# Decoder layer on one core: rows of C through DRAM with a broadcasting transfer in place of a TensorE spread and a ScalarE copy

## The edit

Once a batch ScalarE copies the 32 plain rows of B and C out of PSUM into SBUF and issues a transfer of the 16 rows of C to a DRAM tensor. At each step ScalarE issues a load of one row (2 KB) from DRAM that writes it to all 128 partitions of one half of c_sb. The load stands ahead of the decays of the step's feed slot; from the third step on it waits until the weighing two steps back has read that half. GpSimd waits for the load instead of the copy. The C spread on TensorE with its wait for the feed, and the copy on ScalarE, are gone; the B spread waits for the feed before it. The PSUM slot of the projection is free when ScalarE has copied the rows (before: when VectorE had read it).

```diff
+    c_dram = nc.dram_tensor("c_scratch", (NS, S), fp32, kind="Internal").ap()
...
-            dtlow = sb("dtlow", [RANK, S])
+            low = sb("low", [2 * (NS + RANK), S])
+            dtlow, bc_rows = low[0:RANK, :], low[2 * RANK:2 * RANK + 2 * NS, :]
...
-            bc_read = signal("bc_read", 1, credit=True)
+            bc_read = signal("bc_read", 1)
...
-            c_spread = signal("c_spread", NS)
-            c_copied = signal("c_copied", NS, credit=True)
+            rows_ready = signal("rows_ready", 1, credit=True)
+            c_stored = signal("c_stored", 16)
+            c_loaded = [signal(f"c_loaded{k}", 16 * NS // 2) for k in range(2)]
...
-                        ("xp", 0, (bc_read, 1, 1)), ("wo", 1, (x1_ready, 2, 0)), ("dt", 0, (dt_evac, 1, 1)),
+                        ("xp", 0, (rows_ready, 1, 1)), ("wo", 1, (x1_ready, 2, 0)), ("dt", 0, (dt_evac, 1, 1)),
...
# TensorE, in a slot
                             if s == 0:
                                 pe.wait_ge(*bc_ready(i, 1))
-                            pe.wait_ge(*(c_copied(i, s) if s else c_copied.before(i, NS)))
+                            else:
+                                pe.wait_ge(*fed(i, s))
                             spread(s).then_inc(b_spread.sem, 1)
...
-                        if scanning:
-                            pe.wait_ge(*fed(i, s + 1))
-                            spread(NS + s).then_inc(c_spread.sem, 1)
...
# ScalarE
-                def c_copy(i, s):
-                    act.wait_ge(*c_spread(i, s + 1))
+                def store_rows(b):
+                    act.wait_ge(*rows_ready(b, 1))
+                    act.sem_inc(c_issued, 1)
+                    act.dma_start(c_dram, bc_rows[NS:2 * NS, :]).then_inc(c_stored.sem, 16)
+
+                def load_row(i, s):
+                    if s == 0:
+                        act.wait_ge(*c_stored(i, 16))
+                        act.wait_ge(*bc_ready(i, 1))
                     if s >= 2:
                         act.wait_ge(*weighed(i, s - 1))
-                    copy(c_sb[:, s % 2, :], BC[:, :]).then_inc(c_copied.sem, 1)
+                    act.sem_inc(c_issued, 1)
+                    act.dma_start(c_sb[:, s % 2, :], c_dram[s].partition_broadcast(P)).then_inc(c_loaded[s % 2].sem, 16)
...
-                        copy(dtlow[:, :], sc_slot("xp", 0)[6 * NS:6 * NS + RANK, 0, :]).then_inc(dtlow_ready.sem, 1)
+                        copy(dtlow, sc_slot("xp", 0)[6 * NS:6 * NS + RANK, 0, :]).then_inc(dtlow_ready.sem, 1)
+                        act.wait_ge(*bc_read(b, 1))
+                        copy(bc_rows, sc_slot("xp", 0)[0:2 * NS, 0, :]).then_inc(rows_ready.sem, 1)
+                        store_rows(b)
...
-                        if n - 1 in STEP_AT and STEP_AT[n - 1][1]:
-                            c_copy(i, STEP_AT[n - 1][0])
+                        if s >= 0 and not scanning:
+                            load_row(i, s)
                         if s >= 0:
                             decays(i, 2 * s + scanning)
...
# GpSimd, ahead of the weighing
-                        pool.wait_ge(*c_copied(i, s + 1))
+                        pool.wait_ge(*c_loaded[s % 2](i, 16 * (s // 2 + 1)))
```

More of the change, by code:

```diff
@@ L370, in decoder_kernel @@
             sum_issued = sem("sum_issued")
+            c_issued = sem("c_issued")
             a_step = sem("a_step")
@@ L669, in dt_proj @@
                         m = 2 * k + e
-                        last = mm(o[:, e, :], dtw_sb[:, m * P:(m + 1) * P], dtlow[:, :], start=True, stop=True)
+                        last = mm(o[:, e, :], dtw_sb[:, m * P:(m + 1) * P], dtlow, start=True, stop=True)
                     last.then_inc(dt_done.sem, 1)
@@ L800, in _ @@
                 for sig in (inp_evac, in_evac, xt_evac, ct_evac, dt_evac, kn_evac, v_evac, qn_evac, exp_done, pt_evac, inv_copied,
-                            c_copied, dtlow_ready):
+                            dtlow_ready, rows_ready):
                     sig.open(act)
@@ L1070, in _ @@
                 V.tensor_scalar(A[:, :, :], A[:, :, :], -1.0, None, ALU.mult)
-                for sig in (bc_read, qr_read, out_ready, x1_ready, yt_read, gated):
+                for sig in (qr_read, out_ready, x1_ready, yt_read, gated):
                     sig.open(dve)
```

## The program it belongs to

```python
x_dbl = jnp.einsum('bdl,ed->bel', x, x_proj_w)
dt_low, Bm, Cm = jnp.split(x_dbl, [dt_rank, dt_rank + d_state], axis=1)
dt = jnp.einsum('brl,dr->bdl', dt_low, dt_proj_w)
dt = jax.nn.softplus(dt + dt_proj_b[None, :, None])
A = -jnp.exp(A_log)
...
def step(state, inp):
    d, b, c, u = inp
    dA = jnp.exp(d[..., None] * A)
    state = state * dA + (d * u)[..., None] * b[:, None, :]
    y = jnp.einsum('bdn,bn->bd', state, c)
    return (state, y)
...
x = x + _L0_attn_ref(_layernorm(x, axis=-1), ...)
x = x + _L0_xattn_ref(ctx_1024, _layernorm(x, axis=-1), ...)
x = x + _L0_ffn_ref(_layernorm(x, axis=-1), ...)
```

## Where the time went without the edit

| | before |
|---|---|
| median of 3 runs | 1410.65 us (1409.53 to 1415.71) |
| the profiled execution's own time | 1411.76 us |
| its span | 1410.0 us |
| TensorE matmul busy (PE) | 1100.7 us, 78% |
| TensorE weight load busy (PEld) | 590.7 us, 42% |
| VectorE busy (DVE) | 1092.7 us, 77% |
| ScalarE busy (ACT) | 704.0 us, 50% |
| GpSimd busy (POOL) | 467.0 us, 33% |
| transfers of the kind software_dynamic, share of 16 DMA engines | 67.11 MB, 24.0% |
| transfers of the kind hardware_dynamic | 48.80 MB, 10.1% |

### One profiled run, no edit

One profiled execution on the slowest core, in us unless ns is written; L12 is line 12 of the kernel. 1 busy time (PEld: TensorE's weight loads), 2 busy tenths in 40 slices (PEclk: granted clock), 3 DMA queues, 4 the chain that ended last, 5 costly groups with the idle time before them and its releaser, 6 DMA issues. The chain is left out here.

```text
span 1410.0 us, 16742 instructions
## 1 busy us (share of the span) xinstructions
PE 1100.7 (78%) x5490; PEld 590.7 (42%) x5490; DVE 1092.7 (77%) x1214; ACT 704.0 (50%) x1479; POOL 467.0 (33%) x172
## 2 busy tenths in 40 slices
PE   5658886996887779778786986987882266899997
PEld 3225443543444434345453534544441233444443
DVE  4698888768988877797899679889889689734344
ACT  2367765426666642566665327776611133444443
POOL 0034444302444432044444203444466234311010
PEclk9589987997999989879998997998896578999999
DMA  8034444400844442054443503554540320112020
GB/s 288 1 74 88 100 98 86 109 0 12 183 86 86 91 83 75 10 134 98 97 98 76 165 0 79 128 112 90 102 119 0 133 116 0 32 59 89 0 89 30
DMA packets 35249, 116.93 MB, mean 83 GB/s; under 512 B 6352, under 2 KB 7120, under 8 KB 25952
## 3 DMA queue, kind: packets, MB, share of 16 engines
q0 software_dynamic: 9216, 67.11, 24.0%
q1 hardware_dynamic: 25952, 48.80, 10.1%
HBM read 36.21 MB, written 8.39 MB: 32 GB/s over the span
## 5 line engine op out<-in xcount | busy, mean ns | idle before, releaser
L1294 POOL TENSOR_TENSOR ring<-ring,c_sb 128x2048 f32<-128x2048 f32 x64 | 289.8, 4529 | 448.2 <-DVE ring L1061 398.9
L1061 DVE TENSOR_TENSOR_SCAN ring<-dA,ring 128x2048 f32<-128x2048 f32 x64 | 286.4, 4476 | 34.3 <-ACT dA L829 34.3
L556 PE MATMUL SC<-k_sb,queries 128*128 128x512 f32 (+3 forms) x512 | 200.8, 504 | 14.5 <-ACT queries L795 6.8
L593 PE MATMUL AV<-probsT,v_sb 128*64 128x128 f32 x1280 | 107.5, 300 | 112.0 <-DVE heads_out L1043 110.9
L817 ACT ACTIVATE probs<-SC,nmax 128x128 f32<-128x128 f32 (+3 forms) x256 | 132.2, 525 | 92.1 <-DVE nmax L1030 91.8
L829 ACT ACTIVATE dA<-dt,A 128x511 f32<-128x511 f32 x256 | 170.5, 721 | 5.4 <-DVE dA L1147 5.4
L1053 DVE TENSOR_TENSOR ring<-du,BC 128x2048 f32<-128x2048 f32 x64 | 145.4, 2272 | 15.6 <-DMA y<-ring 15.5
L795 ACT ACTIVATE probsT<-TR 128x512 f32<-128x512 f32 (+1 forms) x192 | 101.8, 530 | 94.9 <-PE TR L571 93.8
L1030 DVE TENSOR_REDUCE nmax<-SC 128x2 f32<-128x256 f32 (+3 forms) x128 | 104.6, 817 | 38.7 <-PE SC L558 38.0
L1496 DVE SCALAR_TENSOR_TENSOR hlo<-hid,hscale,hhi 128x512 f16<-128x512 f32 x64 | 67.9, 1069 | 84.5 <-ACT hhi L1555 84.5
L593 PEld LDWEIGHTS AV<-probsT,v_sb 128*64 128x64 f32 x1280 | 75.7, 146 | 136.4 <-issue 99.8
(11 more groups left out here) (189 smaller groups left out, 1846.0 us busy)
## 6 DMA issues: line engine op xcount, KB each, us to landing
y<-ring POOLq DMA_DIRECT2D x64, 1024.0 KB, 7.2
xn<-in_x SPq DMA_DIRECT2D x5, 1024.0 KB, 5.1
zn<-x_scratch SPq DMA_DIRECT2D x5, 1024.0 KB, 7.4
xs<-in_x SPq DMA_DIRECT2D x4, 1024.0 KB, 10.8
queries<-rot SPq DMA_DIRECT2D x64, 64.0 KB, 5.0
x_scratch<-xs SPq DMA_DIRECT2D x4, 1024.0 KB, 5.0
chunk<-in_w_blocks SPq DMA_DIRECT2D x4, 1024.0 KB, 9.9
xres<-x_scratch SPq DMA_DIRECT2D x4, 1024.0 KB, 6.8
```

Source lines behind the costliest of these rows:

```text
L556: mm(o[:, e, 0:keys], q_sb[:, g % 2, 2 * a + e, qt * P:(qt + 1) * P], k_sb[:, g, 0:keys], start=True, stop=False)
L593: last = mm(AV[VD * e:VD * (e + 1), 0:P], v_sb[:, kt, VD * g:VD * (g + 1)], probsT[:, n % 2, e * (qt + 1) + kt, :], start=kt == 0, stop=kt ...
L1061: V.tensor_tensor_scan(r, dA[s % 2][:, :, :].rearrange("p m l -> p (m l)"), r, 0.0, ALU.mult, ALU.add)\
L1294: G.tensor_tensor(ring[s % 2][:, :, :], ring[s % 2][:, :, :], c_sb[:, s % 2, :].unsqueeze(1).broadcast_to([P, NI, S]), ALU.mult).then_inc( ...
```

## Timing with the edit

Change in run time: +0.44%.

The changed kernel takes 1418.76 us in the median of five runs (1418.0 to 1419.6). The ratio is 1.0044, with a 95% interval of 1.0031 to 1.0058: slower by 0.44%, where 1.0% faster was forecast. So ratios, and not medians, are compared between experiments. The span of the profiled execution grew from 1410.0 to 1417.3 us.

The account below looks back on a forecast made before the run. VectorE was taken as nearest the bound in the attention loop, TensorE beside it. 15 us plus 4 us won, less about 4 us, gave about 15 us: 1396 us, 1.0% faster, range 1380 to 1415 us.

Parts of the forecast that it names:

- how much of the removed work is on the path: Attention loop with the scan: only slots where VectorE waits were counted as on the path, 15 us and 4 us.
- 37 for TensorE: VectorE's waits for scores and rotary projection: 37 waits at 0.41 us each were to give 15 us.
- 18 for the decays: VectorE's waits for the decays from ScalarE: 18 waits at 0.23 us each were to give 4 us.
- 4 us for the transfers and the new wait: Set against the gain: about 4 us for the new wait in ScalarE's order and 16.8 MB of added transfers.
- ScalarE's issue: 64 added load issues on ScalarE, each assumed to hold it 0.37 us, leaving 0.23 us kept a step.
- The way to a slower kernel that the prediction named: Attention loop: load's wait for weighing holds ScalarE 0.5 us in 64 steps, costs 32 us; chance 0.14 of over 0.5% slower.
- The rows copied and stored once a batch: Once a batch, the copied rows and their store were to fall under the output projection, at no cost.

## Afterwards

### Why the prediction was wrong

**The main cause.** The kernel became slower because the row loads occupy the DMA engines that also carry the accumulations into y. Each load writes 256 KB, which is 0.82 us of all 16 engines, beside a 1 MB accumulation that takes 7 us and on which a feed of VectorE often waits. Three runs and the change itself show it from both sides; each ratio is to the kernel before. With all but the first two loads of a batch left out the kernel took 1411.11 us, the time of the kernel before (ratio 1.000, 0.9987 to 1.0013). With each load cut to 16 partitions, all issues and waits kept, it took 1412.63 us (1.0013). With such loads added to the kernel before, into a buffer that nothing reads, and nothing else changed, it took 1417.98 us (1.0051), against 1418.76 us for the whole change (1.0044). The loss also lies where feeds wait for y. From the first to the last scan of each of the four batches the changed kernel takes 2.1, 1.4, 0.1 and 3.0 us longer than the one without the loads, and its feeds wait 1.4, 2.5, -0.1 and 2.2 us longer for y; another 1.0 us comes before the first scan. The DMA page of the Trainium skill (DMA: Bandwidth & Descriptors, section "Queues, rings and completion order") says that each DMA engine takes turns between the queues that have work for it, a packet at a time. The traces agree: the accumulation's landing grew from 7.2 to 7.6 us in the median, and from 7.0 to 8.5 us where the load was issued 0.22 us behind it.

**The step that failed first: how much of the removed work is on the path.** The prediction counted VectorE's waits (37 for TensorE, 18 for the decays) and gave each of them the full length of what was taken away, 0.41 and 0.23 us, together 19 us. The measured value of all that was taken away is nothing, within 2 us: the kernel without spread, copy and loads took 1411.11 us, the one before beside it 1410.25. The waits show why. With the loads left out the wait for scores fell from 38.0 to 33.8 us and the one for the rotary projection from 13.2 to 13.0. The wait for the decays, counted with 4 us, did not move (34.3 to 34.2). The longest of these waits, 6.0 us once in each of the first three batches, ends a chain that does not pass the copy. It can be followed in the timeline of the kernel before: TensorE projects the next batch's context (3.60 us), ScalarE copies the result (1.03 us) and then computes the decays, and the copy of C comes only at 269.00 us.

```profile
257.86 3.60 PE L625 MATMUL SC<-ctxb,inp_sb 128*128 128x512 f32 x8
...
261.50 1.03 ACT L795 ACTIVATE padded<-SC 128x1024 f32<-128x1024 f32 x1 [2.84 <-PE SC L625]
...
262.42 1.32 ACT L829 ACTIVATE dA<-dt,A 128x511 f32<-128x511 f32 x2
...
263.77 4.42 DVE L1061 TENSOR_TENSOR_SCAN ring<-dA,ring 128x2048 f32<-128x2048 f32 x1 [6.00 <-ACT dA L829]
```

Part of what TensorE won it spent waiting for VectorE: its wait for heads_out, the attention's output that VectorE writes, rose from 110.9 to 121.1 us without the loads and to 123.8 us with them. The other side was tried too: with the C spread put back on TensorE, loads kept, the kernel took 1419.25 us (1.0048), no more than the measurement can tell from the change. And of the little that VectorE won, it gave the same 4.2 us back by waiting longer for y (15.5 to 19.7 us), since an accumulation takes its 7 us however early the feed is ready.

**The term that was too small: 4 us for the transfers and the new wait.** With and without the loads the kernel differs by 0.44% by the ratios, about 6 us (7.7 us between the two medians). The trace before had it in plain sight: VectorE waited 15.5 us for y in 8 feeds, so the accumulations were on the path in some steps, and whatever shares the engines with them is too. In the changed kernel that wait is 25.7 us, in the one without loads 19.7, a difference of 6.0 us. With the spread put back it was 21.3 us at the same time of the kernel, and VectorE waited 5.1 us more for scores instead, so the agreement of 6.0 us with the loss is in part luck.

**Where the won time went: TensorE's clock.** The kernel without the loads is ahead of the kernel before for most of its way: its last batch begins 3.2 us earlier. It then loses 2.5 us in one step, from the twelfth to the thirteenth scan of that batch, which takes 14.71 us in place of 12.20. In both kernels the granted clock falls to 0.50 there (the level of 1.2 GHz) after TensorE has waited 1.8 to 1.9 us for heads_out. In the kernel before it is back at 1.00 by 988 us, less than 4 us later; without the loads it stays at 0.50 from 982 to 990 us, and the same 12 value matmuls take 1.55 us in place of 0.88. The kernel before, then the one without the loads (window; length; busy us of PE, PEld, DVE, ACT, POOL; clock, DMA share, GB/s):

```profile
985.00:987.00 2.00, 2.00 (x12) 1.39 (x10) 2.00 (x1) 1.60 (x5) 0.00 (x0) 0.50 0.97 197
988.00:996.00 8.00, 6.84 (x67) 5.10 (x69) 5.46 (x11) 5.68 (x17) 5.41 (x2) 1.00 0.19 38
```

```profile
982.00:990.00 8.00, 6.30 (x37) 4.45 (x36) 4.54 (x6) 3.54 (x13) 4.50 (x1) 0.50 0.41 84
```

Over the whole step the clock is 0.87 in the kernel before and 0.65 without the loads, with narrow loads and in the changed kernel alike. It is 0.77 (14.95 us) with the spread put back and 0.69 (13.92 us) with the loads added to the kernel before. So this slow stretch needs neither the full loads nor the missing spread, and what makes it long is not shown. That missing work on TensorE lowers the clock is thus no explanation of the loads' loss: the spread put back brought nothing, and the loads cost 0.51% in a kernel that had kept its spreads. Whether it took back the won time in the kernel without loads stays open, as no run put the spread back without the loads.

**What came as forecast.** ScalarE's issue takes 0.33 us where 0.37 was taken from SyncE. The way to a slower kernel that the prediction named, ScalarE held before the decays by the wait for the weighing two steps back (about 1428 us), did not happen: the kernel is slower by 5.6 us between the two medians and not by 17, the trace shows one such wait of 1.2 us, and the narrow loads, which keep that wait, cost almost nothing (1.0013). The rows copied and stored once a batch were forecast at no cost, and that holds in the later batches: from the last scan of a batch to the first of the next pass 72.4, 72.5 and 72.1 us in the kernel before and 72.5, 72.6 and 71.9 in the changed one. Ahead of the first batch it does not: the first scan starts 1.6 us later (80.9 for 79.3 us), and 0.6 us later without the loads.

**What stays open.** Whether the loads could be placed so that they meet no accumulation that matters. Issued one slot later, the kernel took 1424.58 us (1.0087): the feeds' waits for y fell to 19.7 us, but 47 of 64 loads then ran beside the accumulation that the next feed waits for. The rows came late and the weighings with them: the last weighing started 4.19 us after its scan (0.09 us in the changed kernel), and that is most of the 6.2 us between the two profiled spans. Scans that started beside a weighing also took longer, 292.8 us in all where the change has 287.7, but the last scan ended only 1.7 us later. Open too is whether the loads slow the other transfers on the path: the small ones of rotated queries landed in 6.2 us in the median for 5.0, but in 5.3 us with the loads added to the kernel before.

### What to carry to other kernels

Work taken off an engine is worth something only where the waits that it ends run through that work: follow one of them back in the timeline before counting all. A broadcast from DRAM costs the DMA engines for every partition that it writes, not for the row that it reads; before adding one, look for an engine that already waits for a transfer, since that wait says that the DMA engines are on the path although they are busy for about half of the time (a share of 0.52 from 860 to 990 us in the kernel before). To price such a change, add its transfers to the kernel before: here that one run gave the whole loss. When two traces are compared by windows, take the windows between the same two instructions: at the same time on the clock the kernels here are up to 10 us apart in their work, and a slow stretch falls inside one window and outside the other.

### What the runs showed of the hardware

- A load of 2 KB to 128 partitions moves 256 KB: 3.5 us from issue to landing in the median, about 0.82 us of all 16 DMA engines, and 8.7 us at worst beside an accumulation. Cut to 16 partitions it landed in 2.6 us and left the accumulations as they were (7.2 us in the median).
- A scan on VectorE that starts while GpSimd still weighs is held until the weighing ends: 5.73 us with an overlap of 1.45 us and 4.62 us with one of 0.33 us, where most take 4.4 us; the kernel before has such scans too (5.64 us with an overlap of 1.36 us). SBUF — State Buffer of the Trainium skill, section "Who interferes with whom", says that a VectorE instruction with two SBUF inputs contends with a GpSimd instruction that reads SBUF, and that the one that issues first blocks the other. The scan has two such inputs (dA and ring), and these figures agree. So a transfer that makes GpSimd late can cost VectorE time without any wait in VectorE's list.
